# Attention weights loaded one stage ahead, and the wide attentions' output row added by GpSimd

## What was changed

The weights of each attention are now allocated around the stage ahead of it, and that stage's SyncE issues their load: in the stage of the state-space kernel for the first attention, behind the load of the bias diagonals for the second (2 MB), as the first DMA of the experts' block for the first wide one (2 MB), and as the first of the sorted experts' block for the second wide one (2 MB). In the narrow attention the output row is still added by VectorE, but behind the last set-up step, so that GpSimd doesn't wait for it. In the wide attentions the product with the ones is gone; GpSimd scales the row once, and adds it to the four samples of a group once these are normalised and staged.

```diff
-def head_attention(k, E, nk, weights, gate_col=None, clip=None):
+def head_attention(k, E, nk, ahead, gate_col=None, clip=None):
...
-            @block.sync
-            def _(sp):
-                sp.dma_start(w[:, :, :, :], weights["w"].rearrange("e p n c -> p e n c")).then_inc(loaded.sem, 16)
-                sp.dma_start(bcol[:, :, :], weights["bcol"].rearrange("e p n -> p e n")).then_inc(loaded.sem, 16)
...
                 dve.memset(v_sb[:, :, :, :, :], 0.0).then_inc(set_up.sem, 1)
                 dve.wait_ge(set_up.sem, set_up.upto(5))
-                if not itself:
-                    ...
                 for n in range(2):
                     heads = v_sb[:, :, :, n, 0:H // 2 * HC].rearrange("p u t (hj c) -> p (u t) hj c", c=HC)
                     dve.memset(heads[:, :, :, DH:DH + 1], 1.0).then_inc(set_up.sem, 1)
+                if not itself:
+                    dve.wait_ge(loaded.sem, loaded.upto(NL))
+                    dve.tensor_scalar(orow[:, :], orow[:, :], gate_col, None, ALU.mult).then_inc(rows_added.sem, 1)
+                    dve.wait_ge(rows_added.sem, rows_added.upto(1))
+                    dve.tensor_tensor(k.x_all[:, :, :], k.x_all[:, :, :], bc(orow[:, :].unsqueeze(1), [P, B, P]),
+                                      ALU.add).then_inc(rows_added.sem, 1)
+                    dve.wait_ge(rows_added.sem, rows_added.upto(2))
...
-def wide_attention(k, scale, weights, gate_col, answered=None):
+def wide_attention(k, scale, ahead, gate_col, answered=None):
...
+                def add_row(g):
+                    pool.wait_ge(staged.sem, staged.upto(g + 1))
+                    pool.tensor_tensor(carry[:, g:g + 1], k.cols[:, 0:1], k.cols[:, 0:1], ALU.mult)
+                    x = k.x_all[:, TG * g:TG * (g + 1), :]
+                    pool.tensor_tensor(x, x, bc(orow[:, :].unsqueeze(1), [P, TG, P]), ALU.add).then_inc(shifted.sem, 1)
...
                 for g in range(2, G):
                     copy(g)
+                    add_row(g - 2)
...
+                add_row(G - 2)
+                add_row(G - 1)
...
                     if e == 0:
                         pe.wait_ge(added.sem, added.upto(g))
-                        pe.matmul(k.ps[:, SY, :].rearrange("p (t c) -> p t c", c=P), k.ones[0:1, :],
-                                  bc(orow[0:1, :].unsqueeze(1), [1, TG, P]), start=True, stop=False)
                     for t in range(TG):
                         mm = pe.matmul(k.ps[:, SY, t * P:(t + 1) * P], oT[:, e % 2, t * P:(t + 1) * P], w[:, e, 3, :],
-                                       start=False, stop=e == E - 1 and t == TG - 1)
+                                       start=e == 0 and t == 0, stop=e == E - 1 and t == TG - 1)
...
                 def add(n):
                     dve.wait_ge(y_ps.sem, y_ps.upto(n + 1))
+                    dve.wait_ge(shifted.sem, shifted.upto(n // E + 1))
                     add_gated(k, dve, k.x_all, n // E, k.ps[:, SY, :], None, gate_col, added)
...
 def experts(..., beside=None):
...
+                if beside:
+                    beside(sp)
                 with sp.Fori(0, E) as e:
                     sp.wait_ge(w_in.sem, w_in.upto(0, e))
                     sp.dma_start(w_next[:, 0:MC * P], weights["w1"][ds(e, 1)].rearrange("a p m -> p (a m)")
```

More of the change, by code:

```diff
@@ L48 @@
     slots_marked slots_looked_up tokens_found table_ready table_copied
-    answers_landed_4 answers_landed_5 answers_added tops_found all_marked probs_kept marks_in_sbuf
+    answers_landed_4 answers_landed_5 answers_added tops_found all_marked probs_kept marks_in_sbuf narrow_in wide_in rows_added
 """.split()
@@ L53 @@
             "answers_stored_2", "answers_landed_0", "answers_landed_1", "answers_landed_2", "answers_landed_3",
-            "answers_landed_4", "answers_landed_5")
+            "answers_landed_4", "answers_landed_5", "narrow_in", "wide_in")
 FROM_POOL_DMA = ("queue_landed_0", "queue_landed_1", "queue_landed_2", "queue_landed_3", "answers_landed_0",
@@ L432, in _, with narrow_ahead, by_sync, wide_ahead @@
                     take_route(NP - 1)
-def head_attention(k, E, nk, weights, gate_col=None, clip=None):
+def narrow_ahead(k, ctx, E, weights):
+    w = k.sb("ga_w", [P, E, 4, P], ctx=ctx)
+    bcol = k.sb("ga_bcol", [P, E, 3], ctx=ctx)
+    orow = k.sb("ga_orow", [P, P], ctx=ctx) if "orow" in weights else None
+    n = 2 if orow is None else 3
+    loaded = k.sig("narrow_in", n)
+    def by_sync(sp):
+        sp.dma_start(w[:, :, :, :], weights["w"].rearrange("e p n c -> p e n c")).then_inc(loaded.sem, 16)
+        sp.dma_start(bcol[:, :, :], weights["bcol"].rearrange("e p n -> p e n")).then_inc(loaded.sem, 16)
+        if orow is not None:
+            sp.dma_start(orow[:, :], weights["orow"].partition_broadcast(P)).then_inc(loaded.sem, 16)
+    return (w, bcol, orow, loaded, n), by_sync
+def wide_ahead(k, ctx, weights):
+    w = k.sb("wa_w", [P, 8, 4, P], ctx=ctx)
+    orow = k.sb("wa_orow", [P, P], ctx=ctx)
+    loaded = k.sig("wide_in", 2)
+    def by_sync(sp):
+        sp.dma_start(w[:, :, :, :], weights["w"][0:8].rearrange("e p n c -> p e n c")).then_inc(loaded.sem, 16)
+        sp.dma_start(orow[:, :], weights["rows"][0, 1, :].partition_broadcast(P)).then_inc(loaded.sem, 16)
+    return (w, orow, loaded), by_sync
+def alone(k, by_sync):
+    with k.nc.Block() as block:
+        @block.sync
+        def _(sp):
+            by_sync(sp)
+def head_attention(k, E, nk, ahead, gate_col=None, clip=None):
     nc = k.nc
@@ L450, in head_attention @@
     with ExitStack() as ctx:
-        w = k.sb("ga_w", [P, E, 4, P], ctx=ctx)
-        bcol = k.sb("ga_bcol", [P, E, 3], ctx=ctx)
+        w, bcol, orow, loaded, NL = ahead
         xT = k.sb("ga_xT", [P, NX, TG * P], ctx=ctx)
         kv = xT if itself else k.sb("ga_kv", [P, NX, TG * nk], ctx=ctx)
-        orow = None if itself else k.sb("ga_orow", [P, P], ctx=ctx)
         q_sb = k.sb("ga_q", [P, TG * P], ctx=ctx)
@@ L473, in head_attention @@
         pad = k.sb("ga_pad", [P, 2], ctx=ctx)
-        NL = 2 if itself else 3
-        NU = 7 if itself else 9
-        loaded = k.sig("dma_landed", NL)
+        NU = 7
+        rows_added = None if itself else k.sig("rows_added", 2)
         set_up = k.sig("setup_step", NU)
@@ L513, in head_attention @@
         with nc.Block() as block:
-            @block.sync
-            def _(sp):
-                sp.dma_start(w[:, :, :, :], weights["w"].rearrange("e p n c -> p e n c")).then_inc(loaded.sem, 16)
-                sp.dma_start(bcol[:, :, :], weights["bcol"].rearrange("e p n -> p e n")).then_inc(loaded.sem, 16)
-                if not itself:
-                    sp.dma_start(orow[:, :], weights["orow"].partition_broadcast(P)).then_inc(loaded.sem, 16)
             @block.gpsimd
@@ L891, in _ @@
                 dve.wait_ge(set_up.sem, set_up.upto(5))
[L892 to L897, removed]
                 for n in range(2):
@@ L928, in wide_attention @@
     with ExitStack() as ctx:
-        w = k.sb("wa_w", [P, E, 4, P], ctx=ctx)
-        orow = k.sb("wa_orow", [1, P], ctx=ctx)
+        w, orow, loaded = ahead
+        carry = k.sb("wa_carry", [P, G + 1], ctx=ctx)
         xT = k.sb("wa_xT", [P, 2, TG * P], ctx=ctx)
@@ L942, in wide_attention @@
         mean, var, rstd = (k.sb(f"wa_{n}", [P, B], ctx=ctx) for n in ("mean", "var", "rstd"))
-        loaded = k.sig("dma_landed", 2)
         picked = [k.sig(f"answers_landed_{s}", 2 * TG * len(range(s, G, RING))) for s in range(RING)] if answered else None
@@ L961, in wide_attention @@
         added = k.sig("y_added", G)
+        scaled_row = k.sig("pool_step", 1)
+        shifted = k.sig("shifted", G)
         with nc.Block() as block:
[L964 to L967, removed]
             @block.gpsimd
@@ L984, in pick @@
                                                     ).then_inc(picked[g % RING].sem, 16)
+                def add_row(g):
[3 more added lines that the diff above has]
+                    pool.tensor_tensor(x, x, bc(orow[:, :].unsqueeze(1), [P, TG, P]), ALU.add).then_inc(shifted.sem, 1)
                 copy(0)
                 copy(1)
+                pool.wait_ge(loaded.sem, loaded.upto(2))
+                pool.tensor_tensor(carry[:, G:G + 1], k.cols[:, 0:1], k.cols[:, 0:1], ALU.mult)
+                pool.tensor_tensor(orow[:, :], orow[:, :], bc(gate_col, [P, P]), ALU.mult).then_inc(scaled_row.sem, 1)
+                pool.wait_ge(scaled_row.sem, scaled_row.upto(1))
                 if answered:
@@ L1280, in add_gated, with add_gated_rows @@
     last.then_inc(done.sem, 1)
-def add_gated_rows(k, rows_dram):
+def add_gated_rows(k, rows_dram, beside):
     nc = k.nc
@@ L1330, in _, with experts @@
                     dve.tensor_tensor(x, x, k.ps[:, 1 + g % 2, :], ALU.add).then_inc(added.sem, 1)
-def experts(k, E, MC, func, weights, target, up, pair=False, gate_col=None, gated=True):
+def experts(k, E, MC, func, weights, target, up, pair=False, gate_col=None, gated=True, beside=None):
     nc = k.nc
```

(55 more changed lines are left out.)

## The program it belongs to

```
x = x + tanh(g_xattn[0]) * (attention_0(norm(x), ctx) + bo)     # 16 heads of 8 ("narrow")
x = x + tanh(g_ffn[0])   * mixture of 8 self-attentions, 2 of 8 for each token (narrow)
x = x + tanh(g_xattn[1]) * sparse attention with a state-space part and a small network
x = x + tanh(g_ffn[1])   * 8 routed and 2 shared experts
x = x + tanh(g_xattn[2]) * (attention_2(norm(x), ctx) + bo)     # 16 heads of 64 ("wide"), ctx of 120 rows
x = x + tanh(g_ffn[2])   * 2 of 8 experts, tokens sorted by expert
x = x + tanh(g_xattn[3]) * (attention_3(norm(x), ctx) + bo)     # wide
x = x + tanh(g_ffn[3])   * 2 of 8 experts with a capacity
```

## Where the time went without the edit

| what | value |
| --- | --- |
| time, median of 3 | 7403.61 us (7402.38 to 7411.14) |
| the profiled execution's own time | 7399.0 us |
| its span in the profile | 7397.2 us |
| busy share: TensorE, VectorE, ScalarE, GpSimd | 86%, 72%, 50%, 25% |
| mean granted TensorE clock | 0.92 |
| GpSimd, one 128x512 f32 TENSOR_TENSOR with a broadcast operand (L535) | 1040 ns |
| GpSimd in the first wide attention, 4900 to 5100 us | 1.75 us busy in 200 |
| first vector operation of the second wide attention | 5942.71 us, after 14.30 us idle until a gather of the answers landed |

### Its profile

How to read it: one execution, slowest core, us unless ns; L and a number is a source line. 1 busy time by engine, 2 the same in 40 slices (tenths; PEclk the granted TensorE clock), 3 DMA queues, 4 the chain that set the end, 5 groups by cost and what they waited for, 6 DMA issues and landing times. The chain is left out here.

```text
span 7397.2 us, 183779 instructions
## 1 busy us (share of the span) xinstructions
PE 6360.0 (86%) x72876; PEld 4310.7 (58%) x72876; DVE 5296.2 (72%) x12921; ACT 3677.8 (50%) x7765; POOL 1876.7 (25%) x3750
## 2 busy tenths in 40 slices
PE   2886799999999999998576979899996989999692
PEld 1444466666666666665345745677774767777471
DVE  7886677777777777777997578677777768777642
ACT  1343355555555555555454532566663456666320
POOL 0220233333333333332232300000002551000147
PEclk9897899999999999999666889899997989999796
DMA  1000000000000000000000100000002310000232
GB/s 43 2 2 2 19 2 2 2 2 2 2 2 2 2 2 2 2 3 2 4 1 22 30 4 2 12 1 1 2 1 72 81 53 11 1 2 1 76 95 83
DMA packets 93143, 121.29 MB, mean 16 GB/s; under 512 B 16612, under 2 KB 61927, under 8 KB 91975
## 3 DMA queue, kind: packets, MB, share of 16 engines
q1 hardware_dynamic: 75046, 74.47, 3.2%
q0 software_dynamic: 17280, 35.42, 2.1%
HBM read 71.18 MB, written 38.80 MB: 15 GB/s over the span
## 5 line engine op out<-in xcount | busy, mean ns | idle before, releaser
L810 DVE TENSOR_REDUCE ga_max<-ps 128x8 f32<-128x1024 f32 (+1 forms) x1152 | 1348.1, 1212 | 267.3 <-PE ps L608 249.3
L753 ACT ACTIVATE nx_all<-ps 128x1024 f32<-128x1024 f32 (+1 forms) x1152 | 1123.6, 1021 | 608.2 <-PE ps L641 602.2
L829 DVE TENSOR_TENSOR ga_turned<-ps,cols 128x512 bf16<-128x512 bf16 x576 | 398.2, 691 | 554.8 <-PE ps L615 554.8
L608 PE MATMUL ps<-ga_k,nx_all 32*128 32x128 f32 (+1 forms) x18432 | 689.2, 286 | 22.1 <-issue 21.1
L630 PE MATMUL ps<-nx_all,ga_k 32*128 32x512 f32 (+1 forms) x4608 | 664.2, 646 | 3.3 <-DVE ga_max L810 3.3
L535 POOL TENSOR_TENSOR nx_all<-ga_q,cols 128x512 f32<-128x512 f32 x576 | 586.9, 1040 | 297.2 <-ACT ga_q L760 297.2
L747 ACT COPY ga_raw<-ps 128x256 f32<-128x256 f32 x576 | 214.6, 373 | 883.5 <-PE ps L670 881.2
L608 PEld LDWEIGHTS ps<-ga_k,nx_all 32*128 32x128 f32 x18432 | 582.5, 189 | 115.0 <-issue 67.7
L662 PE MATMUL ps<-nx_all,ga_v 128*18 128x128 f32 (+1 forms) x18432 | 632.6, 279 | 5.2 <-ACT nx_all L753 5.2
L1176 DVE TENSOR_REDUCE wa_sums<-wa_p 128x4 f32<-128x480 f32 x512 | 332.1, 649 | 355.4 <-ACT wa_p L1118 355.4
L552 POOL TENSOR_TENSOR ga_parts<-ga_max,ones 128x16 bf16<-128x16 f32 x576 | 127.3, 221 | 1661.2 <-DVE ga_max L810 1383.0
(11 more groups left out here) (486 smaller groups left out, 12991.5 us busy)
## 6 DMA issues: line engine op xcount, KB each, us to landing
answered_in_order<-nx_all SPq DMA_DIRECT2D x39, 256.0 KB, 2.0
cv_h<-conv_rows SPq DMA_DIRECT2D x8, 1024.0 KB, 5.9
kept_rows<-nx_all SPq DMA_DIRECT2D x2, 4096.0 KB, 17.3
answered<-nx_all SPq DMA_DIRECT2D x32, 256.0 KB, 2.1
answered_early<-nx_all SPq DMA_DIRECT2D x28, 256.0 KB, 2.3
wa_w<-in_a_w SPq DMA_DIRECT2D x2, 2048.0 KB
nxT_all<-in_m_w SPq DMA_DIRECT2D x2, 2048.0 KB, 19.3
out<-x_all SPq DMA_DIRECT2D x8, 512.0 KB, 3.2
```

The lines of the kernel that those rows point to most:

```text
L608: mm = pe.matmul(k.ps[:, SS + rg, j * nk:(j + 1) * nk], qm[rows, e % 2, j, t * P:(t + 1) * P], k_sb[rows, e % 2, t * nk:(t + 1) * nk], sta ...
L753: act.activation(pT[0:nk, s % 2, 8 * half:8 * half + 8, :].rearrange("p h n -> p (h n)"), k.ps[0:nk, at:at + 2, :].rearrange("p a n -> p ( ...
L810: dve.tensor_reduce(negmax[:, s % 2, 8 * half:8 * half + 8].rearrange("p (a h) -> p a h", a=2), k.ps[:, SS + 2 * half:SS + 2 * half + 2, 0 ...
L829: dve.tensor_tensor(turned[:, s % 2, :, :], bc(k.ps[:, SO, 256:320].bitcast(BF).unsqueeze(1), [P, 4, P]), bc(k.cols[:, 8:12].unsqueeze(2), ...
```

## Forecast, written ahead of the run

TensorE was taken to set the pace in the wide attentions, busy 195.66 of 200 us at full granted clock. The terms 28 + 10 + 4 + 8 + 1 - 7 - 1 make 43 us gained, so 7361 us, range 7345 to 7380.

## Measured

Change in run time: -0.45%.

| | before | after |
| --- | --- | --- |
| median | 7402.99 us (7391.66 to 7411.14, 6 runs) | 7371.43 us (7366.21 to 7374.12, 6 runs) |
| ratio, 95% interval | | 0.9955, 0.9945 to 0.9965 |
| the profiled execution's span | 7397.2 us | 7368.7 us |
| mean granted TensorE clock | 0.92 | 0.923 |

The change makes the kernel 33 us faster by the ratio (0.0045 x 7403), with an interval of 26 to 41 us. The two spans differ by 28.5 us. Forecast were 7361 us and a range of 7345 to 7380: the measured time is in the range, but the forecast gain of 43 us lies just outside the interval of the measured one.

A forecast was written before the change was run, and what follows sets the result against it.

The forecast's parts named there:

- The row product is TensorE's own time: Wide attentions: TensorE sets the pace, so removing the row product saves 1.05 us for each of 32 groups, 33.6 us.
- 28 of its 33.6 us would be realised: Wide attentions: about 28 us gained, since some of the 33.6 us turns into short waits for ScalarE or VectorE.
- GpSimd's additions cost nothing: Wide attentions: nearly idle GpSimd gets 32 additions of about 1 us, which come rounds before VectorE needs them.
- The first attention would start 10 us sooner: First narrow attention: GpSimd starts at about 133 in place of 143.32, no longer behind the 8.69 us addition; 10 us gained.
- The second narrow attention 4 us sooner, the first wide one 8 us: Attention starts: about 4 us of TensorE's 10.09 us wait gained; first wide one about 8 us sooner than 4633.13.
- The second wide attention is held by its gathers and not by its weights: Start of the second wide attention: gathers hold it, so loading its weights early gains 1 us.
- 1 us lost to contention with the gathers of the sorted experts: Sorted experts' block: contention of the early load with the gathers may cost 1 us.
- The first expert's weights wait behind the 2 MB: Experts' block: the 2 MB load stands ahead in the same queue; VectorE's 4.2 us wait grows by some 7 us.

## Looking back

### Why the prediction was right in its range and wrong in one step

The main cause of the measured outcome (33 us faster, 26 to 41) is the removal of the product of ones and the output row from TensorE's stream in the two wide attentions. Each group of four samples in a wide attention had, where the groups follow each other evenly, a period of 56.33 us before and 55.28 after, 1.05 us less, and there are 32 groups. With the row change alone the kernel was 22 us faster (13 to 32) and the two attentions 34.1 us shorter, from the first product or the first added answer to the last addition to x. With the early loads alone the kernel was 5 us faster, an interval that includes none. Forecast was a gain of 43 us; most of the 10 us too much is one step, the start of the first attention.

- **The row product is TensorE's own time: right; that 28 of its 33.6 us would be realised: met in part by luck.** The forecast took 1.05 us from one product's start to the next's, 32 times, and put the rest down to new short waits for ScalarE or VectorE. In the full change the two attentions are 14.06 and 13.45 us shorter, 27.5 us, and TensorE's waits for ScalarE in them grew from 26.0 to 30.1 us, 4.1 of the 6.1 us that are missing. But the five kernels without the product are 24.2 to 34.1 us shorter in these two attentions, with nearly the same code. They differ in the first six groups and the last, not in the period between; what sets that was not tested.
- **GpSimd's additions cost nothing: right in effect.** Without them the kernel took 7368.67 us, with them 7371.43, and the period of a group is 55.28 us in both. One takes 1.27 us and not the 1.04 us of the operation that it was estimated from.
- **The first attention would start 10 us sooner: wrong.** It started 1.75 us sooner. The forecast moved VectorE's 8.69 us addition out of GpSimd's wait and took the two engines to be free to run side by side. GpSimd began at 133.01 us, but a one-column operation that otherwise takes 0.19 us took 8.74, as long as the addition. With the row in PSUM, so that VectorE read one operand from SBUF in place of two, the same operation took 0.19 us in the midst of the addition and TensorE started at 134.60 in place of 142.98: the 8.38 us that were missing. The page "SBUF — State Buffer" of the Trainium skill, section "Who interferes with whom", states that a VectorE instruction with two SBUF inputs contends with a GpSimd instruction that reads SBUF. It calls the port pair that the two engines share an exclusive lock. The traces agree, 8.74 us against 0.19.
- **The second narrow attention 4 us sooner, the first wide one 8 us: right for the waits.** TensorE's idle time there fell by 4.3 us (10.09 to 5.80) and 7.9 us (12.07 to 4.21). Little of it reached the end, as said below.
- **The second wide attention is held by its gathers and not by its weights: right.** VectorE waited 14.17 us for the first answer, 14.30 before. The forecast had 1 us of gain here and 1 us lost to contention with the gathers of the sorted experts, for which it had no row; from the end of the first wide attention to this answer the kernel took 1.3 us less, and no run separates the two.
- **The first expert's weights wait behind the 2 MB: right, -6.0 us for the -7 forecast** (the wait went from 4.18 to 10.15 us). Issued behind the experts' weights, the load left a wait of 4.87 us, and the stretch around it was 6.9 us shorter. The page "DMA: Bandwidth & Descriptors" of the Trainium skill, section "Queues, rings and completion order", says that descriptors of a SyncE DMA are consumed in ring order on each DMA engine; both traces agree, 10.15 us against 4.87.

The terms as measured, 27.5 + 1.8 + 4.3 + 7.9 - 6.0, make 35.5 us, and the two spans differ by 28.5. The missing 7 us lie in two stretches. From TensorE's first product of the first narrow attention to that of the second, the kernel after took 1.6 us more, though it waited 4.3 us less at the end of it: 5.9 us were lost. From there to the first product of the first wide attention it took 0.2 us less, where the two waits alone would give 1.9: 1.7 us were lost. The four kernels with this load order agree in that stretch within 0.1 us (3840.73 to 3840.80), and the two with the loads as before have 3840.89 and 3841.61, so scatter hardly explains it; the cause stays open.

For the first of the two, the windows rows of before and after, just behind the attention's start, show a granted clock of 0.87 and 0.75.

```profile
150.00:210.00 60.00, 45.94 (x634) 27.60 (x638) 44.37 (x58) 22.23 (x31) 18.93 (x48) 0.87 0.01 2
```

```profile
150.00:210.00 60.00, 47.95 (x576) 28.13 (x575) 40.79 (x52) 19.90 (x28) 17.31 (x46) 0.75 0.01 2
```

After, TensorE is busy longer with fewer products (576 for 634): it spent more of this stretch at 1.2 GHz and less at 2.4. That can't be all of it, for with the row read from PSUM the clock in these 60 us was 0.90, and less the wait at its end the whole stretch still took 644.6 us. In the two kernels that load each attention's weights at its own start it took 637.4 and 637.1 us. In the four with the early loads and the same code here it took 643.3, 641.9, 641.9 and 634.7. The same code thus differs by 8.6 us from one execution to another, so the 5.9 us are not shown to be a cost of the change; three of the four lie above both of the others, so it isn't excluded either. What sets the moments at which the clock rises was not tested.

### What to carry to other kernels

Where an engine is busy 98% of a stretch at full clock, a small instruction on it costs its whole period, and moving it to an idle engine gives that back: here 1.05 us for each group. Before two engines are set to run side by side, look at what the long instruction reads: a VectorE operation with both operands in SBUF kept GpSimd waiting for its full 8.69 us, and one operand from PSUM freed it. A load that is issued a stage ahead belongs behind the loads which that stage itself waits for: here 6.9 us. And a shorter wait at the start of a stage is not yet a shorter kernel: the waits at the attentions' starts fell by 12 us, and the early loads alone made the kernel 5 us faster, not told apart from zero.

### What the runs showed of the hardware that was not expected

- A GpSimd operation on one column, 128x1, took 8.74 us beside VectorE's 128x8192 addition from SBUF and SBUF, and 0.19 us beside the same addition from SBUF and PSUM. The addition itself took 8.69 us both times.
- The same code from the first attention's start to the first product of the second took 649.1 us in one kernel (142.98 to 792.09) and 8 to 9 us less in another, with the granted clock at 0.75 and 0.83 in the 60 us from 150 on. The executions of the kernel before took 7384.5 to 7418.4 us, so one profile can't place a difference of 5 us. The length of one stage between landmarks sometimes can: from the second narrow attention to the first wide one, four kernels with the same code there took 3840.73 to 3840.80 us.
